# The chunk inverse on four quadrants of the array, with the product taken as P times (I + L)

## The chip, the cores and the metric

The kernel runs on one core of a Trainium2 chip. The metric is the device time of one execution in microseconds, as the median of several runs. The kernel before takes 3919.32 us (three runs, 3917.12 to 3922.36).

## The reference

A gated delta-rule attention layer (2 sequences of 1024 tokens, hidden size 256, 16 key heads and 32 value heads of 128, chunks of 64 tokens) is followed by a mixture of 64 experts, with layer norms around both. What matters here is the attention's inverse of a lower triangular matrix, one 64x64 matrix for each sequence, value head and chunk:

```
A  = -(einsum('bhnid,bhnjd->bhnij', k_beta, kc) * decay) * strict     # strictly lower triangular, 64 x 64
Tm = solve_triangular(eye - A, eye, lower=True, unit_diagonal=True)   # (I - A)^-1
u  = einsum('bhnij,bhnjv->bhniv', Tm, v_beta)
kcd = einsum('bhnij,bhnjd->bhnid', Tm, k_beta * exp(gc))
# then a scan over the chunks: v_new = u - kcd @ S; out = (q*exp(g)) @ S + attn @ v_new; S = S*exp(g_last) + ...
```

As A is nilpotent, the inverse is the product (I + A)(I + A^2)(I + A^4) ... (I + A^32): each round squares A and multiplies the running product P by one more factor.

## The kernel before, in words

`delta_rule` (lines 332 to 1119) takes nearly the whole span. It loops over 16 head pairs (one key head with its two value heads) and in each over 8 blocks of 128 tokens, that is 128 passes of a loop body. A block has two chunks (p), two sequences (b) and two value heads (u): eight 64x64 matrices. Value head u lies on partitions 64u to 64u+63, in SBUF and PSUM. Each engine has its own body with its work written out by hand in a fixed order, and waits for the others by semaphores; an engine does its instructions strictly in that order. TensorE (PE) makes the inverse of the next block, m = n+1, in between the state work of the present one: projections, gram matrices, the two chunk steps st and st+1 (`keys_state`, `values`, `core`, `grow`, `turn_core`, `project_out`).

An fp32 product is two weight loads and two matmul instructions in the trace, so eight products of 64x64 are 16 instructions. The tile `rounds` holds for each matrix L (the power of A), U (its transpose) and PROD (the running product). `turn_u` (L535) makes U by a product with the identity. `first_round` (L549) makes L^T U and U^T L. `next_round` i = 2 to 4 (L558) makes eight products with U and PROD side by side as a 128-column moving operand (L569) and eight that square L (L546); round 5 makes P L and L^2, round 6 P L alone (L572). Every product of value head u has its rows and its columns in the half u of the array: two of the four 64x64 quadrants are used. After a round ScalarE (ACT) copies U and L out of PSUM (`take_ul`, L762, two copies of 256 elements), and VectorE (DVE) adds the old P to P L (`take_p`, L893) before the next round can begin. In round 1 GpSimd (POOL) makes P = I + U (`first_product`, L1064).

The order on DVE (L954) and ACT (L808) decides who waits for whom. In each body DVE does `make_r`, `make_l`, `take_p` 2, `convolve` 0, `update`, `take_p` 3, `make_r`, `convolve` 1, `take_p` 4, `silu`, `gate`, `convolve` 2, `take_p` 5, `convolve` 3, `update`, `add_y`, `take_ssq`, `gate`, `take_p` 6. `convolve(n+2, t)` (L841, three instructions) waits for a tap of ACT, and ACT makes the taps of t = 0 and 1 in `take_raw(n+2, 0)`, after `core_squares(st)` (L775), and those of t = 2 and 3 in `take_raw(n+2, 1)` (L716), after the copies of round 4.

Of the kernel before, what the change touches and what calls it, by code (L numbers as in the profile page):

```python
# [12 lines left out]
P = 128  # L13
# [318 lines left out]
def delta_rule(nc, io, k, pairs):  # L332
# [7 lines left out]
    with ExitStack() as ctx:  # L340
        def sb(name, shape, dt=F32):
            return ctx.enter_context(nc.sbuf_tensor(name, shape, dt))

        bank = [ctx.enter_context(nc.psum_tensor(f"bank{i}", [P, 512], F32)) for i in range(8)]
# [25 lines left out]
        rounds = sb("rounds", [P, 2, 2 * B, 3, C])  # L370
        L_, U_, PROD = 0, 1, 2
# [24 lines left out]
            projected_kq projected_v projected_z ssq_summed grammed turned u_turned squared powered  # L396
# [3 lines left out]
            hist_done kq_squared rn_ready diffed dec_args qg_ready cols_ready q_steps p1_ready  # L400
            s_decayed f_steps f_ready u_copied""")
# [82 lines left out]
        def _(pe):  # L484
# [49 lines left out]

            def turn_u(m):  # L535
                before, this = in_register(pe, 5 * m + 1), in_register(pe, m + 1)
                ready()
                pe.wait_ge(s["ul_out"], before)
                pe.wait_ge(s["p_out"], before)
                pe.wait_ge(s["l_ready"], this)  # L540
                tiles(2 * B, lambda i, h: te.matmul(bank[4][h, i * P:i * P + C], rounds[h, 0, i, L_], k.ident[h, h],
                                                    start=True, stop=True)).then_inc(s["u_turned"], 1)

            def square_l(w):

                return tiles(2 * B, lambda j, h: te.matmul(bank[5][h, j * C:(j + 1) * C], rounds[h, w, j, U_], rounds[h, w, j, L_],  # L546
                                                           start=True, stop=True))

            def first_round(m):  # L549

                this = in_register(pe, m + 1)
                ready()
                pe.wait_ge(s["u_out"], this)
                tiles(2 * B, lambda j, h: te.matmul(bank[4][h, j * P:j * P + C], rounds[h, 0, j, L_], rounds[h, 0, j, U_],
                                                    start=True, stop=True))
                square_l(0).then_inc(s["squared"], 1)

            def next_round(m, i):  # L558


                w = (i - 1) % 2
                this, before, powers = (in_register(pe, x) for x in (m + 1, 5 * m + i, 5 * m + i - 1))
                ready()
                pe.wait_ge(s["ul_out"], before)
                if i == 2:
                    pe.wait_ge(s["p1_ready"], this)
                pe.wait_ge(s["p_out"], powers)
                if i < 5:
                    mm = tiles(2 * B, lambda j, h: te.matmul(bank[4][h, j * P:(j + 1) * P], rounds[h, w, j, L_], rounds[h, w, j, U_:],  # L569
                                                             start=True, stop=True))  # L570
                else:
                    mm = tiles(2 * B, lambda j, h: te.matmul(bank[4][h, j * P + C:(j + 1) * P], rounds[h, w, j, L_],  # L572
                                                             rounds[h, w, j, PROD], start=True, stop=True))
                mm.then_inc(s["powered"], 1)
                if i < 6:
                    square_l(w).then_inc(s["squared"], 1)
# [8 lines left out]
            def values(st, n, slot):  # L585
                this, powers, cores = in_register(pe, st + 1), in_register(pe, 5 * n + 6), in_register(pe, st + 1)
# [67 lines left out]
            first_round(0)  # L654
# [5 lines left out]
            for i in range(2, 7):  # L660
                next_round(0, i)
            sum_squares(1)

            def body(pair, rr, n, odd, crossing, last):
# [15 lines left out]
                first_round(m)  # L680
# [3 lines left out]
                next_round(m, 2)  # L684
# [4 lines left out]
                next_round(m, 3)  # L689
                keys_state(st + 1, slot + 1)  # L690
                project(rr2, V_ + 1, 1, 1, "projected_v")
                next_round(m, 4)
# [6 lines left out]
                next_round(m, 5)  # L699
# [6 lines left out]
                next_round(m, 6)  # L706
# [6 lines left out]
        def _(act):  # L713
# [44 lines left out]
            def take_u(m):  # L758
                act.wait_ge(s["u_turned"], m + 1)
                a.copy(rounds[:, 0, :, U_], bank[4][:].rearrange("p (b x) -> p b x", b=2 * B)[:, :, 0:C]).then_inc(s["u_out"], 1)  # L760

            def take_ul(m, i):  # L762
                act.wait_ge(s["squared"], 5 * m + i)
                if i == 2:
                    act.wait_ge(s["p1_ready"], m + 1)
# [3 lines left out]
                mm.then_inc(s["ul_out"], 1)  # L769
# [28 lines left out]
            take_ul(0, 1)  # L798
            token_major(0, 0, 1)
            take_raw(1, 1)  # L800
            for i in range(2, 6):
                take_ul(0, i)
# [5 lines left out]
            def body(pair, rr, n, odd, crossing, last):  # L808
# [4 lines left out]
                take_ul(m, 1)  # L813
# [4 lines left out]
                take_ul(m, 2)  # L818
                token_major(m, q, 1)
                core_scaled(st)  # L820
                take_ul(m, 3)
                tanh_conv(n + 2, 0)
                take_ul(m, 4)
                take_raw(n + 2, 1)
                take_values(st + 1)
                take_ul(m, 5)
# [11 lines left out]
        def _(dve):  # L838
# [40 lines left out]
            def make_l(m, q):  # L879
# [3 lines left out]
                for p in range(2):  # L883
                    for b in range(B):
                        i = p * B + b
                        mm = v.scalar_tensor_tensor(out=rounds[:, 0, i, L_], in0=bank[3][:, i * P:i * P + C], scalar=l_scale[:, p, b:b + 1],
# [6 lines left out]
            def take_p(m, i, q):  # L893
                dve.wait_ge(s["powered"], 5 * m + i - 1)
                if i < 5:
                    dve.wait_ge(s["u_copied"], 4 * m + i)
                out = inv[:, 2 * q:2 * q + 2].rearrange("p s b x -> p (s b) x") if i == 6 else rounds[:, i % 2, :, PROD]
                v.tensor_tensor(out, bank[4][:].rearrange("p (b x) -> p b x", b=2 * B)[:, :, C:], rounds[:, (i - 1) % 2, :, PROD],  # L898
                                ALU.add).then_inc(s["p_out"], 1)
# [37 lines left out]
            v.memset(credits[:, 5:6], 0.0).then_inc(s["p_out"], 1)  # L937
# [7 lines left out]
            make_l(0, 0)  # L945
            for t in range(4):
                convolve(1, t)
            for i in range(2, 7):
                take_p(0, i, 0)
# [4 lines left out]
            def body(pair, rr, n, odd, crossing, last):  # L954
# [28 lines left out]
        def _(pool):  # L983
# [80 lines left out]
            def first_product(m):  # L1064
                pool.wait_ge(s["p_out"], 5 * m + 1)
                pool.wait_ge(s["u_out"], m + 1)
                mm = g.tensor_tensor(rounds[:, 1, :, PROD], rounds[:, 0, :, U_], k.ident_half[:].unsqueeze(1).broadcast_to([P, 2 * B, C]), ALU.add)
                mm.then_inc(s["p1_ready"], 1)

# [645 lines left out]
```

## Time and profile before

| | |
|---|---|
| median of 3 runs | 3919.32 us |
| profiled execution, its own time | 3914.27 us |
| its span | 3912.5 us |
| PE busy | 3557.6 us (91%) |
| DVE, ACT, POOL busy | 2157.9, 1862.6, 1857.3 us |
| granted TensorE clock, mean | 0.938 |
| one block in the middle (gram to gram) | 25.35 us |

Times in the rows are microseconds from the span's start unless marked ns. A matmul's end is modelled and matmuls overlap, so the time that a group of matmuls takes is read from its start to the start of the next group. PE is busy through the whole of the attention; the other engines are idle for a good part of every block.

### The profile page before, as it was taken

How to read it: one execution, taken by the hardware profiler on the slowest of the kernel's cores; microseconds unless marked ns; L12 is line 12 of the kernel's file. 1: busy time of each engine (PE TensorE's matmuls, PEld its weight loads, DVE VectorE, ACT ScalarE, POOL GpSimd, SP SyncE). 2: the span in 40 equal slices, each digit the busy share in tenths (PEclk: the TensorE clock that was granted, in tenths of full speed). 3: DMA queues.
4: the chain of work that ended last, by engine and by line, in shares of the span. 5: the costliest groups of instructions: out<-in, count | busy, mean ns of one | idle time of the engine just before them, and what ended most of it. 6: DMA issues, size and time to landing. Idle time of an engine off the chain costs nothing. (4 is left out here: it accounts for less than half of the span.)

```text
span 3912.5 us, 130075 instructions
## 1 busy us (share of the span) xinstructions
PE 3557.6 (91%) x47040; PEld 2834.0 (72%) x47040; DVE 2157.9 (55%) x5571; ACT 1862.6 (48%) x5771; POOL 1857.3 (47%) x4112
## 2 busy tenths in 40 slices
PE   2799999999999999999999999999999999956671
PEld 2687878787787878787878787877878787843560
DVE  2455655565555655565556555655556555667114
ACT  2455555555555555555555555555555555551000
POOL 1354445444454445444544454444544454440673
PEclk8899999999999999999999999999999999977555
DMA  9101010101010001011010101010100000001555
GB/s 117 37 16 25 16 29 17 27 14 25 20 25 16 25 21 22 19 22 24 16 25 17 29 17 28 13 25 20 25 16 25 21 22 21 20 19 27 129 132 113
DMA packets 113998, 124.76 MB, mean 32 GB/s; under 512 B 17140, under 2 KB 105684, under 8 KB 113236
## 3 DMA queue, kind: packets, MB, share of 16 engines
q1 hardware_dynamic: 107608, 113.78, 13.3%
q0 software_dynamic: 6144, 7.09, 1.2%
q8 instruction: 230, 3.77, 0.4%
q14 instruction: 16, 0.13, 0.0%
HBM read 103.00 MB, written 17.01 MB: 31 GB/s over the span
## 5 line engine op out<-in xcount | busy, mean ns | idle before, releaser
L898 DVE TENSOR_TENSOR rounds<-bank,rounds 128x256 f32<-128x256 f32 x516 | 218.2, 423 | 1064.2 <-ACT rounds L767 1063.3
L847 DVE SCALAR_TENSOR_TENSOR conv<-raw,conv_w,conv 128x256 f32<-128x256 f32 x1560 | 751.2, 482 | 47.2 <-ACT conv L725 10.1
L491 PE MATMUL bank<-xT,w_proj 128*128 (+1 forms) x2080 | 585.6, 405 | 45.3 <-DMA w_proj<-in_w_proj 45.3
L1080 POOL TENSOR_TENSOR core_ms<-core_ss,q_scale 128x2 f32<-128x2 f32 x256 | 50.4, 197 | 914.2 <-ACT squares L778 914.0
L491 PEld LDWEIGHTS bank<-xT,w_proj 128*128 128x128 f32 x2080 | 361.9, 194 | 121.1 <-issue 67.5
L1074 POOL TENSOR_TENSOR state_d<-state,s_dec 128x512 f32<-128x512 f32 x256 | 266.6, 1041 | 364.8 <-DVE state L918 350.8
L569 PE MATMUL bank<-rounds 64*64 64x128 f32 x6192 | 422.1, 275 | 4.2 <-DVE rounds L898 4.2
L569 PEld LDWEIGHTS bank<-rounds 64*64 64x64 f32 x6192 | 328.6, 132 | 111.2 <-issue 111.2
L546 PE MATMUL bank<-rounds 64*64 64x64 f32 x10320 | 407.3, 218 | 0.0
L752 ACT ACTIVATE vb<-bank,v_scale 128x128 f32<-128x128 f32 x516 | 163.7, 373 | 457.5 <-PE bank L522 453.5
L546 PEld LDWEIGHTS bank<-rounds 64*64 64x64 f32 x10320 | 373.8, 135 | 0.0
L767 ACT COPY rounds<-bank 128x256 f32<-128x256 f32 x516 | 189.9, 368 | 326.2 <-PE bank L546 322.6
L1022 POOL TENSOR_TENSOR rn<-ssq,pow_half 128x8 f32<-128x8 f32 x130 | 212.9, 1638 | 190.2 <-DVE ssq L876 190.2
L729 ACT ACTIVATE th<-conv 128x512 f32<-128x512 f32 x260 | 163.5, 629 | 282.9 <-DVE conv L847 282.9
L784 ACT ACTIVATE core_n<-bank,core_f 128x128 f32<-128x128 f32 x512 | 165.3, 387 | 256.0 <-POOL core_f L1088 256.0
L632 PE MATMUL bank<-w_out,gated 128*128 128x256 f32 x1024 | 272.4, 388 | 7.3
L491 PE MATMUL bank<-xT,w_z 128*128 (+1 forms) x1032 | 278.3, 392 | 0.0
L768 ACT COPY rounds<-bank 128x256 f32<-128x256 f32 x645 | 242.7, 376 | 25.3 <-PE bank L546 16.8
L725 ACT ACTIVATE conv<-raw,conv_w 128x256 f32<-128x256 f32 x520 | 236.1, 501 | 8.4
L905 DVE SCALAR_TENSOR_TENSOR r<-bank,ks_scale,vb 128x128 f32<-128x128 f32 x512 | 154.9, 344 | 151.1 <-PE bank L582 151.1
L1086 POOL TENSOR_TENSOR core_rs<-core_var,pow_half 128x2 f32<-128x2 f32 x256 | 212.4, 830 | 21.3
L1060 POOL TENSOR_TENSOR qg<-kkq,e_blk 128x128 f32<-128x128 f32 x516 | 219.1, 456 | 0.0
(280 smaller groups left out, 7190.7 us busy)
## 6 DMA issues: line engine op xcount, KB each, us to landing
e_blk<-e_rows SPq DMA_DIRECT2D x260, 128.0 KB, 3.9
g_blk<-g_rows SPq DMA_DIRECT2D x262, 64.0 KB, 3.0
w_gate_up<-in_w_gate_up SPq DMA_DIRECT2D x64, 192.0 KB, 2.9
w_proj<-in_w_proj SPq DMA_DIRECT2D x17, 512.0 KB, 4.0
table<-zeros_wide SPq DMA_DIRECT2D x32, 262.0 KB, 9.5
part<-table SPq DMA_DIRECT2D x32, 256.0 KB, 10.4
w_down<-in_w_down SPq DMA_DIRECT2D x16, 384.0 KB, 5.2
w_z<-in_w_proj SPq DMA_DIRECT2D x17, 256.0 KB, 3.0
```

The lines of the kernel that those rows point to most:

```text
L491: mm = te.matmul(bank[bk][:, place * 2 * BLK:(place + 1) * 2 * BLK], w, k.xT[:, kt, bass.ds(rr * 2, 2)].rearrange("p c b i -> p b c i"), s ...
L546: return tiles(2 * B, lambda j, h: te.matmul(bank[5][h, j * C:(j + 1) * C], rounds[h, w, j, U_], rounds[h, w, j, L_], start=True, stop=True))
L569: mm = tiles(2 * B, lambda j, h: te.matmul(bank[4][h, j * P:(j + 1) * P], rounds[h, w, j, L_], rounds[h, w, j, U_:], start=True, stop=True))
L632: mm = te.matmul(bank[2][:, 0:H], gated[:, u].rearrange("p b i -> p (b i)"), w_out[:, u], start=(u == 0), stop=(u == 1))
L725: a.activation(conv[:, t], raw[:, t, :, 0:BLK], ACT.Copy, scale=conv_w[:, t, 0:1]).then_inc(s["tap_in"], 1)
L768: mm = a.copy(rounds[:, i % 2, :, L_], bank[5][:, 0:2 * B * C].rearrange("p (b x) -> p b x", b=2 * B))
L847: v.scalar_tensor_tensor(out=conv[:, t], in0=raw[:, t, :, w:w + BLK], scalar=conv_w[:, t, w:w + 1], in1=conv[:, t], op0=ALU.mult, op1=ALU. ...
L898: v.tensor_tensor(out, bank[4][:].rearrange("p (b x) -> p b x", b=2 * B)[:, :, C:], rounds[:, (i - 1) % 2, :, PROD], ALU.add).then_inc(s[" ...
L1022: g.tensor_tensor(rn[:].rearrange("p k s b -> p (k s b)"), ssq[:].rearrange("p k s b -> p (k s b)"), k.pow_half[:], ALU.pow).then_inc(s["r ...
L1060: mm = g.tensor_tensor(qg[:, 2 * q + p, b], twice(kkq[:, q, b, p, 2]), e_blk[:, :, b, p * C:(p + 1) * C], ALU.mult)
L1074: g.tensor_tensor(f(state_d), f(state), s_dec[:, slot].rearrange("p b u -> p (b u)").unsqueeze(2).broadcast_to([P, 2 * B, D]), ALU.mult).t ...
L1086: g.tensor_tensor(core_rs[:], core_var[:], k.pow_half[:, 0:B], ALU.pow).then_inc(s["f_steps"], 1)
```

## The change

All three products of a round (U, L and the new P) are now 64-column products of their own. The second sequence's result (b = 1) goes to the other half of PSUM partitions and to another bank, so that the four quadrants of the array take one product each; from round to round that matrix changes halves. The addition of P is moved into the weights: DVE makes `plus_one` = L + I from the copied L (`add_one`), and P (I + L) comes out of PSUM finished. One ACT copy of 768 elements a partition takes U, L and P out together (`take_round`, rounds 1 to 4; two copies of 256 after round 5). POOL's `first_product` goes. PE waits for U and L of the round before at the start of a round, and for `one_added` ahead of the third product; round i needs `add_one(m, i - 1)`.

```diff
-        rounds = sb("rounds", [P, 2, 2 * B, 3, C])
-        L_, U_, PROD = 0, 1, 2
+        rounds = sb("rounds", [P, 2, B, 2, 3, C])
+        plus_one = sb("plus_one", [P, B, 2, C])
+        U_, L_, PROD = 0, 1, 2
...
+            def units(fn):
+                for p in range(2):
+                    for u, b in ((0, 0), (1, 1), (1, 0), (0, 1)):
+                        mm = fn(b, p, u)
+                return mm
...
-            def next_round(m, i):
+            def a_round(m, i):
...
-                pe.wait_ge(s["ul_out"], before)
-                if i == 2:
-                    pe.wait_ge(s["p1_ready"], this)
-                pe.wait_ge(s["p_out"], powers)
+                if i == 1:
+                    pe.wait_ge(s["u_out"], this)
+                else:
+                    pe.wait_ge(s["ul_out"], before)
+
+                def product(out, left, right):
+                    def one(b, p, u):
+                        h = (u + (i - 1) * b) % 2
+                        o = (h + b) % 2
+                        return te.matmul(rounds_out[u_half(o), b, p, out], left(b, p, u_half(h)), right(b, p, u_half(h)), start=True, stop=True)
+                    return units(one)
...
                 if i < 5:
-                    mm = tiles(2 * B, lambda j, h: te.matmul(bank[4][h, j * P:(j + 1) * P], rounds[h, w, j, L_], rounds[h, w, j, U_:],
-                                                             start=True, stop=True))
...
+                    product(U_, at(L_), at(U_))
                 if i < 6:
-                    square_l(w).then_inc(s["squared"], 1)
+                    product(L_, at(U_), at(L_))
+                ready()
+                pe.wait_ge(s["one_added"], ones)
+                plus = lambda b, p, h: plus_one[h, b, p]
+                mm = product(PROD, plus, (lambda b, p, h: k.ident_half[h]) if i == 1 else at(PROD))
+                mm.then_inc(s["squared" if i < 6 else "inverted"], 1)
...
-            def take_ul(m, i):
+            def take_round(m, i):
                 act.wait_ge(s["squared"], 5 * m + i)
...
                 if i < 5:
-                    a.copy(rounds[:, i % 2, :, U_], bank[4][:].rearrange("p (b x) -> p b x", b=2 * B)[:, :, 0:C]).then_inc(s["u_copied"], 1)
-                mm = a.copy(rounds[:, i % 2, :, L_], bank[5][:, 0:2 * B * C].rearrange("p (b x) -> p b x", b=2 * B))
+                    a.copy(rounds[:, i % 2].rearrange("p b s w x -> p b (s w x)"), pair_bank[:, :, 0:6 * C]).then_inc(s["ul_out"], 1)
...
+            def add_one(m, i):
+                if i == 0:
+                    dve.wait_ge(s["l_ready"], m + 1)
+                else:
+                    dve.wait_ge(s["ul_out"], 5 * m + i)
+                v.tensor_tensor(plus_one[:].rearrange("p b s x -> p (b s) x"), rounds[:, i % 2, :, :, L_].rearrange("p b s x -> p (b s) x"),
+                                k.ident_half[:].unsqueeze(1).broadcast_to([P, 2 * B, C]), ALU.add).then_inc(s["one_added"], 1)
...
                 make_r(st, slot)
                 make_l(m, q)
-                take_p(m, 2, q)
+                add_one(m, 0)
                 convolve(n + 2, 0)
+                add_one(m, 1)
                 update(st, False)
-                take_p(m, 3, q)
+                add_one(m, 2)
                 make_r(st + 1, slot + 1)
                 convolve(n + 2, 1)
-                take_p(m, 4, q)
+                add_one(m, 3)
                 silu(n + 2, 0, odd)
                 gate(st, odd, 0)
                 convolve(n + 2, 2)
-                take_p(m, 5, q)
+                add_one(m, 4)
                 convolve(n + 2, 3)
                 update(st + 1, last)
                 add_y(st, 2 * rr)
+                add_one(m, 5)
                 take_ssq(n + 2)
                 gate(st + 1, odd, 1)
-                take_p(m, 6, q)
+                take_inverse(m, q)
```

PE's and ACT's own orders keep their places: each `next_round(m, i)` becomes `a_round(m, i)`, each `take_ul(m, i)` becomes `take_round(m, i)`.

## Rows read from the trace of the kernel before

**Rows 1.** Page, part 1: busy time, share and instructions of each engine.

```profile
PE 3557.6 (91%) x47040; PEld 2834.0 (72%) x47040; DVE 2157.9 (55%) x5571; ACT 1862.6 (48%) x5771; POOL 1857.3 (47%) x4112
```

**Rows 2.** Timeline of PE, one block: start, duration, engine, line, operation, count, idle before.

```profile
2073.75 1.05 PE L513 MATMUL bank<-kkq 128*128 128x128 f32 x8
2074.73 0.66 PE L582 MATMUL bank<-state,kkq 128*64 128x128 f32 x8
...
2078.88 0.68 PE L554 MATMUL bank<-rounds 64*64 64x64 f32 x16
2079.40 0.63 PE L546 MATMUL bank<-rounds 64*64 64x64 f32 x16
2079.96 0.66 PE L600 MATMUL bank<-state,qg 128*64 128x128 f32 x8
...
2081.72 1.09 PE L569 MATMUL bank<-rounds 64*64 64x128 f32 x16
...
2083.20 0.71 PE L615 MATMUL bank<-vt,kdec 64*128 64x128 f32 x8
...
2086.39 0.66 PE L582 MATMUL bank<-state,kkq 128*64 128x128 f32 x8
...
2088.04 1.09 PE L569 MATMUL bank<-rounds 64*64 64x128 f32 x16
...
2089.43 0.61 PE L591 MATMUL bank<-r,inv 64*64 64x128 f32 x8
...
2091.20 0.68 PE L572 MATMUL bank<-rounds 64*64 64x64 f32 x16
...
2092.28 0.66 PE L600 MATMUL bank<-state,qg 128*64 128x128 f32 x8
...
2096.02 1.10 PE L504 MATMUL bank<-ones_col,sq 128*64 128x1 f32 x32
...
2099.10 1.05 PE L513 MATMUL bank<-kkq 128*128 128x128 f32 x8
```

**Rows 3.** Timeline of ACT in the same block.

```profile
2080.08 0.37 ACT L767 COPY rounds<-bank 128x256 f32<-128x256 f32 x1 [1.49 <-PE bank L546]
...
2081.25 0.28 ACT L778 ACTIVATE squares<-bank 128x128 f32<-128x128 f32 x1 [0.53 <-PE bank L605]
...
2082.38 0.91 ACT L725 ACTIVATE conv<-raw,conv_w 128x256 f32<-128x256 f32 x2
...
2090.38 0.60 ACT L721 COPY raw<-bank 128x512 f32<-128x512 f32 x1
```

**Rows 4.** Timeline of DVE in the same block.

```profile
2075.55 0.61 DVE L905 SCALAR_TENSOR_TENSOR r<-bank,ks_scale,vb 128x128 f32<-128x128 f32 x2 [0.73 <-PE bank L582]
...
2083.73 0.42 DVE L898 TENSOR_TENSOR rounds<-bank,rounds 128x256 f32<-128x256 f32 x1 [6.47 <-ACT rounds L767]
2084.07 1.52 DVE L847 SCALAR_TENSOR_TENSOR conv<-raw,conv_w,conv 128x256 f32<-128x256 f32 x3
2085.50 0.74 DVE L918 TENSOR_TENSOR state<-bank,state_d 128x256 f32<-128x256 f32 x2
```

**Rows 5.** Timeline of all engines ahead of the loop, where waits lie open.

```profile
132.53 0.91 ACT L725 ACTIVATE conv<-raw,conv_w 128x256 f32<-128x256 f32 x2
...
133.07 2.96 DVE L847 SCALAR_TENSOR_TENSOR conv<-raw,conv_w,conv 128x256 f32<-128x256 f32 x6 [5.63 <-ACT conv L725]
...
139.35 0.42 DVE L898 TENSOR_TENSOR rounds<-bank,rounds 128x256 f32<-128x256 f32 x1
139.88 0.88 PEld L569 LDWEIGHTS bank<-rounds 64*64 64x64 f32 x16 [3.27 <-issue]
```

**Rows 6.** Busy time by stretch: length, PE, PEld, DVE, ACT, POOL, granted clock, DMA, GB/s.

```profile
2017.40:2020.30 2.90, 0.00 (x0) 0.00 (x0) 0.91 (x2) 0.00 (x0) 1.87 (x10) 0.79 0.35 90
2020.30:2025.90 5.60, 5.58 (x24) 4.43 (x24) 1.71 (x7) 1.15 (x4) 2.37 (x6) 0.50 0.18 37
...
2073.75:2099.10 25.35, 25.29 (x358) 20.43 (x357) 15.11 (x42) 13.80 (x43) 12.68 (x30) 1.00 0.05 16
```

More of the change, by code:

```diff
@@ L342, in sb @@
             return ctx.enter_context(nc.sbuf_tensor(name, shape, dt))
-        bank = [ctx.enter_context(nc.psum_tensor(f"bank{i}", [P, 512], F32)) for i in range(8)]
+        bank = [None if i in (4, 5) else ctx.enter_context(nc.psum_tensor(f"bank{i}", [P, 512], F32)) for i in range(8)]
+        pair_bank = ctx.enter_context(nc.psum_tensor("pair_bank", [P, 2, 512], F32))
+        rounds_out = pair_bank[:, :, 0:6 * C].rearrange("p b (s w x) -> p b s w x", s=2, w=3)
         w_proj = sb("w_proj", [P, KT, Z_, P])
@@ L533, in ready @@
                 pe.wait_ge(s["started"], 1)
-            def turn_u(m):
-                before, this = in_register(pe, 5 * m + 1), in_register(pe, m + 1)
-                ready()
-                pe.wait_ge(s["ul_out"], before)
[L539 to L542, printed above, removed]
@@ L551, in first_round @@
                 this = in_register(pe, m + 1)
                 ready()
[L553 to L556, printed above, removed]
-            def next_round(m, i):
+                if not at_start(m):
+                    pe.wait_ge(s["p_out"], in_register(pe, m))
@@ L561, in next_round @@
+                pe.wait_ge(s["l_ready"], this)
+                for b in range(B):
+                    for p in range(2):
+                        for u in range(2):
+                            h = u_half(u)
+                            mm = te.matmul(rounds_out[h, b, p, U_], rounds[h, 0, b, p, L_], k.ident[h, h], start=True, stop=True)
+                mm.then_inc(s["u_turned"], 1)
+            def a_round(m, i):
                 w = (i - 1) % 2
-                this, before, powers = (in_register(pe, x) for x in (m + 1, 5 * m + i, 5 * m + i - 1))
+                this, before, ones = (in_register(pe, x) for x in (m + 1, 5 * m + i - 1, 6 * m + i))
@@ new lines, in a_round @@
+                at = lambda what: lambda b, p, h: rounds[h, w, b, p, what]
+                if i < 5:
+                    product(U_, at(L_), at(U_))
+                if i < 6:
+                    product(L_, at(U_), at(L_))
[4 more added lines that the diff above has]
+                mm.then_inc(s["squared" if i < 6 else "inverted"], 1)
@@ L585, in values @@
             def values(st, n, slot):
-                this, powers, cores = in_register(pe, st + 1), in_register(pe, 5 * n + 6), in_register(pe, st + 1)
+                this, powers, cores = in_register(pe, st + 1), in_register(pe, n + 1), in_register(pe, st + 1)
                 ready()
@@ L885, in make_l @@
                         i = p * B + b
-                        mm = v.scalar_tensor_tensor(out=rounds[:, 0, i, L_], in0=bank[3][:, i * P:i * P + C], scalar=l_scale[:, p, b:b + 1],
+                        mm = v.scalar_tensor_tensor(out=rounds[:, 0, b, p, L_], in0=bank[3][:, i * P:i * P + C], scalar=l_scale[:, p, b:b + 1],
                                                     in1=dec[:, 0, p, b], op0=ALU.mult, op1=ALU.mult)
@@ L891, in make_l, with take_inverse @@
                                 dec[:, 1].rearrange("p s b x -> p (s b) x"), ALU.mult).then_inc(s["attn_ready"], 1)
[L893 to L899, printed above, removed]
+            def add_one(m, i):
+                if i == 0:
+                    dve.wait_ge(s["l_ready"], m + 1)
+                else:
+                    dve.wait_ge(s["ul_out"], 5 * m + i)
+                v.tensor_tensor(plus_one[:].rearrange("p b s x -> p (b s) x"), rounds[:, i % 2, :, :, L_].rearrange("p b s x -> p (b s) x"),
+                                k.ident_half[:].unsqueeze(1).broadcast_to([P, 2 * B, C]), ALU.add).then_inc(s["one_added"], 1)
+            def take_inverse(m, q):
+                dve.wait_ge(s["inverted"], m + 1)
+                v.tensor_copy(inv[:, 2 * q:2 * q + 2].rearrange("p s b x -> p b s x"), rounds_out[:, :, :, PROD]).then_inc(s["p_out"], 1)
             def make_r(st, slot):
@@ L945, in _ @@
             make_l(0, 0)
+            add_one(0, 0)
             for t in range(4):
                 convolve(1, t)
-            for i in range(2, 7):
-                take_p(0, i, 0)
+            for i in range(1, 6):
+                add_one(0, i)
+            take_inverse(0, 0)
             silu(1, 0, 1)
```

62 lines of the change are left out of this document (22 added, 40 removed).

## The prediction

> **What bounds the kernel now.** The page's first part shows PE busy for 91% of the span and no other engine above 55% [rows 1]. PE's timeline through one block (2073.75 to 2099.10, 25.35 us) says more: each group starts where the one before it ends, without a stall [rows 2], and the table by stretch has PE busy for 25.29 of those 25.35 us at clock 1.00 [rows 6]. So a block is as long as PE's own work. The timelines of ACT and DVE show the opposite: DVE sat idle for 6.47 us ahead of one `take_p` [rows 4], ACT for 1.49 us ahead of a copy [rows 3]. What PE saves is gained, 128 times, as long as nothing that PE waits for comes late; and a wait of PE costs its full length, since its order is fixed and everything behind the wait stands still.
>
> **PE's own work.** Eight 64-column products are 16 instructions and take 0.56 us to the start of the next group (2079.40 to 2079.96), some 0.47 of streaming and 0.09 to 0.15 of change-over; that is 29 ns an instruction, with two quadrants at work [rows 2]. Round 1 takes 1.08 us (2078.88 to 2079.96), round 2 1.48 (2081.72 to 2083.20), round 3 the same, round 4 1.39 (2088.04 to 2089.43), round 5 1.08 (2091.20 to 2092.28) [rows 2]. Does the array take four products at once? No row shows it. Two halves by columns (L582, L600) and two by rows (L615) do run side by side: eight instructions in 0.66 to 0.71, where the whole array needs 0.98 for eight (2073.75 to 2074.73) [rows 2]. So 16 instructions take between 0.235 us (twice as fast as now) and 0.47 (as now). I take 0.25: the products differ in quadrant and in bank, and rows and columns each separate already. Then rounds 1 to 3 take 3 x 0.25 + 0.15 = 0.90 us each, round 4 0.75, round 5 0.65, and round 6 saves 0.22. `turn_u` stays on two quadrants. Saved a block: 0.18 + 0.58 + 0.58 + 0.64 + 0.43 + 0.22 = 2.63 us, 337 us in 128 blocks. That is the gain if nothing else changes.
>
> **ACT, DVE, POOL.** A copy of 256 elements takes 0.37 us, one of 512 0.60 [rows 3]; so one of 768 takes 0.83, an estimate by the same slope. It replaces two copies. DVE gets six `add_one` of 0.42 (as `take_p`, same size) [rows 4] and one copy, counted as much, for five additions: some 0.8 us more in a block where it worked 15.11 of 25.35 us [rows 6]. POOL loses an operation that PE met without waiting. Busy time decides none of this; I price it at nothing, covered by the idle time of these engines, except where it lies on one of the three chains below.
>
> **What PE now waits for.** Before, `take_p(i)` was needed by round i + 1; now `add_one(i - 1)` is needed inside round i, a third product further on. On DVE, `add_one` 1 stands behind `convolve` 0, `add_one` 3 behind `convolve` 1, `add_one` 4 behind `convolve` 2. A convolution occupies DVE for 1.43 us (2084.07 to 2085.50) and starts only when ACT has made its tap. I go through the block on the old time scale.
>
> *Round 2.* Round 1 starts at 2078.88 and ends 0.18 earlier than before, so `core` starts at 2079.78 and ACT's squares at 2081.07 (1.29 after it, as 2079.96 to 2081.25). The taps begin 1.13 later (2081.25 to 2082.38) at 2082.20 [rows 2, 3]; DVE starts to convolve 0.54 after that (132.53 to 133.07) [rows 5], at 2082.74, is free at 2084.17, and ends `add_one` 1 at 2084.59. PE starts 0.11 later (139.77 to 139.88) [rows 5]: 2084.70. PE itself gets to that product at 2081.72 - 0.18 + 0.50 = 2082.04. Stall: 2.66 us. Queued behind it are `grow`, the V projection and all else of PE. The round ends at 2085.10, where before it was 2083.20.
>
> *Round 3.* `add_one` 2 follows `update`, which follows `grow`; it is done when U and L are, within 0.1 us. `keys_state` starts at 2085.10 + 3.19 - 0.58 = 2087.71 (before 2086.39).
>
> *Round 4.* `make_r` starts 0.82 us after `keys_state` (2074.73 to 2075.55) and takes 0.61 [rows 2, 4]; then 1.43 for `convolve` 1, 0.42, 0.11: the third product starts at 2091.10. PE is there at 2087.71 + 1.65 + 0.50 = 2089.86. Stall: 1.24 us. The round ends at 2091.40 (before 2089.43).
>
> *Round 5.* ACT copies 0.68 us after the start of a last group of 0.47 (2079.40 to 2080.08) [rows 2, 3], so 0.46 after one of 0.25: 2091.56. About 0.72 us later it is free for `take_raw` 1 (0.60), then tap and DVE 0.54, 1.43, 0.42, 0.11: 2095.40. PE is there at 2091.40 + 1.77 + 0.25 = 2093.42. Stall: 1.98 us. `core` of the second step starts at 2095.80 (before 2092.28).
>
> From there to the next gram it is 6.82 us as before (2092.28 to 2099.10) [rows 2]; `add_one` 5 comes in time, as nothing new stands ahead of it, and of round 6's 0.22 I count nothing, since `project_out` behind it waits for DVE's last `gate`. The block ends 3.52 us later than before: 28.87 us. So the saving is there, and 5.88 us of stalls with their restarts eat it. 128 x 3.52 = 451 us.
>
> **The clock.** After 2.90 us without PE work the granted clock was 0.50, the lower level (1.2 GHz), for 5.60 us [rows 6], in which PE did what takes 2.80 at full clock. Stalls of 2.66 and 1.98 us come near that idle time, every block. The price is between 0 and 2.8 us a block; I take 1.4, half, as the stalls are shorter: 179 us.
>
> **Sum.** The profiled execution took 3914 us by its own time, 5 us under the median of the runs: 3914 + 451 + 179 = 4544, about 4540 us.
>
> **Rivals.**
> A. *The array gives no more than now.* Instructions start no closer than 29 ns whatever the quadrants. For it: even 32 instructions with a single moving column take 1.10 us with the tail of the last [rows 2], no less than with 64. Against: those two also load 64 columns of weights each, which may be what takes the time. Then round 1 takes 3 x 0.47 + 0.15 = 1.56 us and `core` starts 0.66 later than in the forecast, round 2's third product adds 0.22, round 3 0.66, the third products of rounds 4 and 5 0.22 each: 1.98 us a block, 253 us: about 4795 us. Chance 0.22. The Trainium skill (TensorE: Matmul & The Clock Gate, "Wait — 56ns, not 53.3ns?") states a floor of about 25 ns from start to start however small the product; by it 16 instructions would take 0.40, and the sum, an estimate, would be about 4715 us. No row here goes below 29 ns, so the trace neither bears the floor out nor breaks it.
> B. *The stalls don't come; faster.* The place is DVE's queue at `add_one` 1, 3, 4. If the sums are there when U and L are done, PE saves 2.63 us a block: 3914 - 337 = 3577 us. It decides at 2082.04 in round 2: `add_one` 1 would have to be 2.66 us earlier. For it: DVE was idle for 6.47 us there, and the copied L is ready in time. Against: DVE does not go past `convolve` 0, whose tap ACT makes only after `core`. Chance 0.09.
> C. *The clock stays at its upper level*: 3914 + 451 = 4365 us. For it: 2.66 us is less than 2.90 [rows 6]. It is the lower end of the forecast, not a case of its own.
> D. *The clock is low for most of each block.* With twice the price of rows 6 (5.6 us) it is 3914 + 451 + 717 = 5080 us. Chance 0.06.
>
> **How the numbers follow.** Forecast (stalls, four quadrants at work, clock between C's and the whole price) 0.63, between 4365 and 4365 + 358 = 4723, and 25 us less for quadrants at 0.235; A 0.22; B 0.09; D 0.06. A range of 4340 to 4850 leaves out B, D and the part of A that meets a low clock, 0.2 in all. Within 0.2% (8 us) of 3919 is about what a measurement can't tell from no change; no case lies there. Faster 0.09, same 0.01, slower 0.90.
>
> **What would show it.** PE's third products of rounds 2, 4 and 5 should wait for DVE, some 2.7, 1.2 and 2.0 us, in nearly all blocks, and the same product of rounds 1, 3 and 6 not; ahead of `add_one` 1 on DVE a convolution, not a copy, should end last. The 15 groups of 16 instructions of a block's rounds should show 0.25 us from start to start (A: 0.47). A block should take about 29 us at full clock, with stretches at 0.50 in many. It is wrong if DVE reaches `add_one` 1 before `core` is done, or if PE's waits sum to under 2.6 us a block.

## The result, and the profile after

The changed kernel takes 4695.4 us (median of four runs, 4692.33 to 4698.69) against 3919.6 us: a ratio of 1.198, 95% interval 1.196 to 1.200. It is slower, as forecast, and 155 us above the predicted time, inside the range. The profiled execution has a span of 4691.4 us at a mean granted clock of 0.887, where before it was 3912.5 us at 0.938. The page's first part, in the order of [rows 1]:

```profile
PE 3544.5 (76%) x55296; PEld 2708.0 (58%) x55296; DVE 2282.7 (49%) x5828; ACT 1986.6 (42%) x5384; POOL 1757.9 (37%) x3982
```

PE has 8256 more matmul instructions, 64 for each of 128 blocks and 64 ahead of the loop, and yet it is busy for less time; its share falls from 91 to 76%. The loss shows as idle time. PE's timeline shows where, in a block without a stretch of lower clock (columns as in [rows 2]):

```profile
314.67 1.05 PE L518 MATMUL bank<-kkq 128*128 128x128 f32 x8
...
319.81 0.69 PE L575 MATMUL pair_bank<-rounds 64*64 64x64 f32 x32
320.32 0.41 PE L575 MATMUL pair_bank<-ident_half,plus_one 64*64 64x64 f32 x16
320.67 0.66 PE L611 MATMUL bank<-state,qg 128*64 128x128 f32 x8
...
322.42 0.69 PE L575 MATMUL pair_bank<-rounds 64*64 64x64 f32 x32
325.64 0.46 PE L575 MATMUL pair_bank<-rounds,plus_one 64*64 64x64 f32 x16 [2.52 <-DVE plus_one L910]
...
327.74 0.69 PE L575 MATMUL pair_bank<-rounds 64*64 64x64 f32 x32
328.25 0.41 PE L575 MATMUL pair_bank<-rounds,plus_one 64*64 64x64 f32 x16
328.59 0.66 PE L593 MATMUL bank<-state,kkq 128*64 128x128 f32 x8
...
330.24 0.69 PE L575 MATMUL pair_bank<-rounds 64*64 64x64 f32 x32
331.92 0.53 PE L575 MATMUL pair_bank<-rounds,plus_one 64*64 64x64 f32 x16 [0.98 <-DVE plus_one L910]
...
334.15 0.46 PE L575 MATMUL pair_bank<-rounds 64*64 64x64 f32 x16
336.36 0.46 PE L575 MATMUL pair_bank<-rounds,plus_one 64*64 64x64 f32 x16 [1.75 <-DVE plus_one L910]
...
343.57 1.05 PE L518 MATMUL bank<-kkq 128*128 128x128 f32 x8
```

Round 1 takes 0.86 us (319.81 to 320.67) where it took 1.08 [rows 2], and 32 instructions are through in 0.51. Rounds 1 and 3 run without a wait. In rounds 2, 4 and 5 the third product waits for DVE. The number in brackets counts from the modelled end of the group before; from the moment PE could have started (0.51 after a group of 32, 0.29 after one of 16) the delays are 2.71, 1.17 and 1.92 us. The block is 28.90 us long, against 25.35. The table of PE's waits (us in total, times, longest) shows the same over the whole run:

```profile
PE pair_bank L575 <- DVE plus_one L910: 681.6, 386, 4.0
PE bank L518 <- issue: 135.4, 36, 4.6
```

386 is three waits in each of 128 blocks and two ahead of the loop. In the kernel before, the second line was this:

```profile
PE bank L513 <- issue: 47.1, 15, 3.4
```

These are gaps ahead of `gram`, the first group of a block, which no engine releases. PE's loop over 16 head pairs jumps back 15 times, and the inner loop in it (three turns of two blocks) jumps back 32 times; before, each of the 15 outer jumps had a gap and no inner one. ACT and DVE in the same block, as in [rows 3, 4]:

```profile
320.80 0.80 ACT L776 COPY rounds<-pair_bank 128x768 f32<-128x768 f32 x1 [1.29 <-PE pair_bank L575]
321.95 0.28 ACT L789 ACTIVATE squares<-bank 128x128 f32<-128x128 f32 x1 [0.35 <-PE bank L616]
...
323.09 0.91 ACT L736 ACTIVATE conv<-raw,conv_w 128x256 f32<-128x256 f32 x2
```

```profile
323.63 1.53 DVE L858 SCALAR_TENSOR_TENSOR conv<-raw,conv_w,conv 128x256 f32<-128x256 f32 x3 [5.06 <-ACT conv L736]
325.07 0.42 DVE L910 TENSOR_TENSOR plus_one<-rounds,ident_half 128x256 f32<-128x256 f32 x1
...
329.92 1.52 DVE L858 SCALAR_TENSOR_TENSOR conv<-raw,conv_w,conv 128x256 f32<-128x256 f32 x3
331.36 0.42 DVE L910 TENSOR_TENSOR plus_one<-rounds,ident_half 128x256 f32<-128x256 f32 x1
```

The copy that `add_one` 1 needs is done at 321.60, and the sum itself takes 0.42 us. But DVE stands idle for 5.06 us ahead of `convolve` 0, then convolves, and begins the sum at 325.07, with no idle time between the two. So the sum is late because of its place in DVE's order; the experiments put this to the test.

The next block has the same waits and a stretch of lower clock. First PE's timeline, then the table by stretch (columns as in [rows 6]):

```profile
354.54 0.46 PE L575 MATMUL pair_bank<-rounds,plus_one 64*64 64x64 f32 x16 [2.52 <-DVE plus_one L910]
354.93 0.77 PE L626 MATMUL bank<-vt,kdec 64*128 64x128 f32 x8
355.63 2.07 PE L496 MATMUL bank<-xT,w_proj 128*128 128x256 f32 x4
...
359.62 1.13 PE L496 MATMUL bank<-xT,w_proj 128*128 128x256 f32 x4
```

```profile
314.67:343.57 28.90, 23.37 (x422) 18.18 (x420) 16.14 (x44) 14.77 (x40) 12.00 (x29) 1.00 0.12 34
351.84:354.54 2.70, 0.18 (x14) 0.07 (x5) 1.79 (x4) 1.02 (x3) 1.11 (x3) 1.00 0.24 80
355.63:357.63 2.00, 2.00 (x6) 1.17 (x4) 1.09 (x3) 1.78 (x7) 1.00 (x1) 0.50 0.00 0
359.62:360.68 1.06, 1.06 (x7) 0.68 (x5) 0.85 (x3) 0.36 (x1) 0.00 (x0) 1.00 0.00 0
```

The clock is still 1.00 in the stall; about a microsecond after PE is back it falls to 0.50 (1.2 GHz), and the V projection takes 2.00 us where the same work takes 1.06 at 1.00. This block takes 30.39 us (343.57 to 373.96). Of 128 blocks 15 are free of such stretches; before it was 113.

### The profile page after: what moved, and what is told of

Same layout as the page of the kernel before. It is cut to its first block and busy times, and to the rows that moved or that the text cites. A ratio compares the mean times of both kernels' runs of the same rounds, so it can differ in the third digit from the quotient of the medians.

```text
span 4691.4 us, 146070 instructions
## 1 busy us (share of the span) xinstructions
PE 3544.5 (76%) x55296; PEld 2708.0 (58%) x55296; DVE 2282.7 (49%) x5828; ACT 1986.6 (42%) x5384; POOL 1757.9 (37%) x3982
## 5 line engine op out<-in xcount | busy, mean ns | idle before, releaser
L575 PE MATMUL pair_bank<-rounds,plus_one 64*64 64x64 f32 x10320 | 303.8, 233 | 681.6 <-DVE plus_one L910 681.6
L575 PEld LDWEIGHTS pair_bank<-rounds,plus_one 64*64 64x64 f32 x10320 | 234.3, 140 | 744.7 <-issue 744.7
L776 ACT COPY rounds<-pair_bank 128x768 f32<-128x768 f32 x516 | 412.1, 799 | 591.2 <-PE pair_bank L575 591.2
L575 PEld LDWEIGHTS pair_bank<-rounds 64*64 64x64 f32 x18576 | 350.4, 142 | 211.6 <-issue 211.6
L575 PE MATMUL pair_bank<-rounds 64*64 64x64 f32 x18576 | 441.5, 233 | 3.0 <-ACT rounds L776 3.0
L934 DVE TENSOR_TENSOR state<-bank,state_d 128x256 f32<-128x256 f32 x480 | 181.3, 419 | 319.6 <-PE bank L626 319.6
L910 DVE TENSOR_TENSOR plus_one<-rounds,ident_half 128x256 f32<-128x256 f32 x774 | 327.5, 423 | 7.6 <-ACT rounds L776 6.0
L518 PE MATMUL bank<-kkq 128*128 128x128 f32 x1032 | 174.6, 324 | 135.4 <-issue 135.4
L518 PEld LDWEIGHTS bank<-kkq 128*128 128x128 f32 x1032 | 163.2, 232 | 154.4 <-issue 149.7
L643 PEld LDWEIGHTS bank<-w_out,gated 128*128 128x128 f32 x1024 | 204.8, 210 | 80.4 <-issue 49.5
```

The lines of the kernel that those rows point to most:

```text
L518: mm = te.matmul(bank[3][:, i * P:(i + 1) * P], kkq[:, q, b, p, 0:2].rearrange("p u i -> p (u i)"), kkq[:, q, b, p, 1:3], start=True, stop ...
L575: return te.matmul(rounds_out[u_half(o), b, p, out], left(b, p, u_half(h)), right(b, p, u_half(h)), start=True, stop=True)
L643: mm = te.matmul(bank[2][:, 0:H], gated[:, u].rearrange("p b i -> p (b i)"), w_out[:, u], start=(u == 0), stop=(u == 1))
L776: a.copy(rounds[:, i % 2].rearrange("p b s w x -> p b (s w x)"), pair_bank[:, :, 0:6 * C]).then_inc(s["ul_out"], 1)
L910: v.tensor_tensor(plus_one[:].rearrange("p b s x -> p (b s) x"), rounds[:, i % 2, :, :, L_].rearrange("p b s x -> p (b s) x"), k.ident_hal ...
L934: mm = v.tensor_tensor(state[:, :, u], bank[bk][:, 0:B * D].rearrange("p (b d) -> p b d", b=B), state_d[:, :, u], ALU.add)
```

## The experiments

**add1_first: one sum moved.** Theory: DVE's order makes the stalls.

```diff
                 add_one(m, 0)
-                convolve(n + 2, 0)
                 add_one(m, 1)
+                convolve(n + 2, 0)
```

> One line moves: add_one 1 ahead of convolve 0 on DVE; everything else is the changed kernel. Theory (DVE's order makes the stalls): round 2's third product no longer waits 2.5 us; add_one 2, which still stands behind update and so behind convolve 0, becomes late by about 0.9 us in round 3; the stalls of rounds 4 (1.0) and 5 (1.75) stay. A block at full clock goes from 28.85 to about 27.2 us (205 us in 128 blocks), and half-clock time falls with the longest stall, about 90 us more: 4400 us (4330 to 4490). Rival 1 (PE waits there for the copied L, and the trace names DVE only because it came last by a little): the stall stays above 2 us and the time within 30 us of 4695. Rival 2 (the stalls move on undiminished, since the taps set the block): round 3 stalls 2.5 us and the time stays within 30 us of 4695.

Measured: 4304.5 us (4257.4 to 4317.4). PE's timeline in a block at full clock, third products of rounds 2 to 5:

```profile
340.46 0.41 PE L575 MATMUL pair_bank<-rounds,plus_one 64*64 64x64 f32 x16
...
343.82 0.46 PE L575 MATMUL pair_bank<-rounds,plus_one 64*64 64x64 f32 x16 [0.62 <-DVE plus_one L910]
...
347.54 0.46 PE L575 MATMUL pair_bank<-rounds,plus_one 64*64 64x64 f32 x16 [0.98 <-DVE plus_one L910]
...
351.93 0.46 PE L575 MATMUL pair_bank<-rounds,plus_one 64*64 64x64 f32 x16 [1.81 <-DVE plus_one L910]
```

The wait of round 2 is gone, round 3 has one of 0.62 us (0.9 expected), the other two are as they were. Both rivals fall. A block takes 26.94 us (27.2 expected). The time is 26 us below the expected range and 95 below its middle. The shorter block is some 33 us of that (0.26 in each of 128); the rest was not separated, but 53 blocks are free of the lower clock instead of 15.

**sums_first: all sums out from behind the convolutions.**

```diff
                 add_one(m, 0)
-                convolve(n + 2, 0)
                 add_one(m, 1)
                 update(st, False)
                 add_one(m, 2)
+                convolve(n + 2, 0)
                 make_r(st + 1, slot + 1)
-                convolve(n + 2, 1)
                 add_one(m, 3)
+                convolve(n + 2, 1)
+                add_one(m, 4)
                 silu(n + 2, 0, odd)
                 gate(st, odd, 0)
                 convolve(n + 2, 2)
-                add_one(m, 4)
...
-                tanh_conv(n + 2, 0)
                 take_round(m, 4)
+                tanh_conv(n + 2, 0)
```

> The sums are moved out from behind the convolutions: DVE does add_one 1, update, add_one 2, convolve 0, make_r, add_one 3, convolve 1, add_one 4, then the rest; ACT copies round 4 ahead of the tanh of the first two taps' tiles. PE's code is that of the changed kernel. Theory (order alone makes the loss): no third product stalls over 0.3 us; a block at full clock takes 28.85 - 2.52 - 0.98 - 1.75 = 23.6 us (22.7 if nothing comes late), under the 25.36 of before; half-clock time nearly goes; the loop-back gaps stay at some 36 x 3.4 us. 3914 + 128 x (23.6 - 25.36) + 88 = 3777 us (3650 to 3900): faster than the kernel before. Rival 1 (the form P(I + L) itself costs the time, since each round now holds copy, sum and product in a row): stalls of the same size with ACT or DVE, above 4300 us. Rival 2 (the tail of the block on DVE becomes the bound, convolve 0 and 1 being later): a block of 25 to 26 us, 3900 to 4050 us.

Measured: 3983.9 us (ratio to before 1.018, 1.016 to 1.021). I had expected it faster than the kernel before, and it is not. From PE's waits:

```profile
PE bank L518 <- issue: 183.5, 47, 4.7
PE bank L611 <- ACT vt L784: 106.1, 128, 0.9
...
PE pair_bank L575 <- DVE plus_one L910: 32.3, 128, 4.0
```

The sums cost 32 us instead of 682, so that part of the theory stands, and rival 1 falls. The time lies in rival 2's range, but its block of 25 to 26 us is not there. Two things ate the rest. The second step's `core` now waits 0.83 us in each block for a copy that stands behind a tanh and the raw copy on ACT, so a block at full clock takes 24.23 us. And a gap stands ahead of `gram` after every jump back, 47 of them (15 outer and 32 inner), though PE's code is that of the changed kernel; 73 of 128 blocks have stretches at 0.50.

**two_quadrants: the new form on two quadrants.** It tells what the quadrants alone are worth.

```diff
-                        h = (u + (i - 1) * b) % 2
-                        o = (h + b) % 2
+                        h = o = u
```

> Each product of the changed kernel stays on its own half (two diagonal quadrants, as before the change); P(I + L), the copies, the sums and every order stay. Theory (four quadrants do halve a group): a group of 16 instructions takes 0.47 us from start to start instead of 0.25; core comes 0.45 later in round 1 and with it the taps and the stall's end, round 3 and the third products add theirs: about 2 us a block, 255 us: 4950 us (4870 to 5020). Rival 1 (the stalls set the block, and quadrants lie in their shadow): within 40 us of 4695. Rival 2 (four quadrants give nothing): the same time and the same 0.25 from start to start.

Measured: 5065.2 us, a ratio of 1.296 to before, 370 us above the changed kernel. A group of 16 now takes 0.49 us from start to start. Rivals 1 and 2 fall. It is 45 us above the range: some of the longer groups lies in the stalls (the waits for sums fall from 682 to 547 us), but no block is free of the lower clock any more (clock 0.876). In the loop PE works for 773 us at 0.50, against 554 in the changed kernel; half of the difference, 110 us, is an estimate of what the clock adds to the 370.

**filled: is it the clock?** Idle time filled with work that nobody needs.

```diff
+                for j in range({2: 17, 4: 6, 5: 12}.get(i, 0)):
+                    te.matmul(pair_bank[:, j % 2, 6 * C:512], k.ident[:], k.ident[:], start=True, stop=True)
                 ready()
                 pe.wait_ge(s["one_added"], ones)
```

> The changed kernel with idle PE time filled: ahead of the waits of the third products of rounds 2, 4 and 5 stand 17, 6 and 12 extra 128-column products into unused PSUM columns (0.12 us each, 2.1, 0.7 and 1.5 us), whose results nobody reads. Theory (the clock falls because of the idle time, and costs about 1.9 us a block): the waits shrink by what the filler takes, the ends of the rounds stay, half-clock stretches nearly go inside the blocks, and a block takes 28.9 us throughout: 3914 + 447 + 88 (loop-back gaps) = 4450 us, with gaps growing by the longer code up to 4500 (4420 to 4530): more work, less time. Rival (the rest above 28.85 a block is waiting and knock-on, not the clock): within 40 us of 4695, or above by the filler.

Measured: 4909.1 us. A miss of sizing: an extra fp32 product is two instructions of 0.12 us, not one, so the filler was twice as long as the stalls. PE's timeline in round 2 of one block:

```profile
470.87 4.06 PE L584 MATMUL pair_bank<-ident 128*128 128x128 f32 x34
```

It settles nothing on the clock, and was run again with half of it, as unrolled_filled. Its loop code on PE is the longest of all, and each of the 32 inner jumps has a gap.

**unrolled: PE's inner loop written out.** Only PE's code changes its form, not its order.

```diff
-                with eng.Fori(0, NB // 2 - 1) as r2:
-                    for odd in range(2):
-                        body(pair, 2 * r2 + odd, pair * NB + 2 * r2 + odd, odd, False, False)
+                for rr in range(NB - 2):
+                    body(pair, rr, pair * NB + rr, rr % 2, False, False)
```

> The changed kernel with PE's inner loop (three turns of two blocks) written out, so that PE jumps back only once per pair of heads, 15 times; the order and the work of every engine stay. Theory (the larger loop body makes PE wait for its own code at the inner jumps): the gaps ahead of gram that no engine releases go from 36 to 15, 21 x 3.6 = 76 us, and with them some half-clock stretches, about 30 us: 4590 us (4560 to 4640). Rival 1 (these gaps are something else, such as transfers of data, or come with code of any form): 36 gaps or more stay, within 20 us of 4695. Rival 2 (longer straight code is fetched too slowly as well): new gaps inside the blocks, above 4715.

Measured: 4536.9 us, 158 us under the changed kernel and 23 below the expected range. PE's waits:

```profile
PE pair_bank L579 <- DVE plus_one L914: 683.2, 386, 4.0
...
PE bank L522 <- issue: 43.2, 15, 3.2
```

The stalls are the same to 2 us; the gaps are the 15 outer ones. So the extra gaps come at the inner jumps and nowhere else. They cost 92 us of waiting (135.4 - 43.2) and, as the rest of 158, some 66 us of lower clock after them, twice what I had put there. The traces bear this out: PE works for 554 us at 0.50 in the changed kernel's loop and for 431 here, and half of the difference is 61 us.

What PE waits for in the gaps stands in the traces' DMA records, which have transfers of instructions in 16 KB pieces. Before and after the change:

```profile
q8 instruction: 230, 3.77, 0.4%
q8 instruction: 439, 7.19, 0.7%
```

In the changed kernel each of the 36 gaps has such a transfer that starts within 0.8 us of the gap's start, 0.06 us after it in the median, and `gram` begins some 2 us after its end. At the 11 inner jumps without a gap none starts in the 4 us ahead of `gram`. It is the same in the kernel before (15 of 15 gaps, and none at 32 inner jumps) and in sums_first (47 of 47 gaps).

**unrolled_filled: the same with the stalls filled.** The filler of the run above, with {2: 9, 4: 3, 5: 6}.

> As the kernel with the written-out loop, and ahead of the third products of rounds 2, 4 and 5 stand 9, 3 and 6 extra products of 128 columns into unused PSUM columns, read by nobody: 18, 6 and 12 instructions of 0.12 us, 2.2, 0.7 and 1.5 us, which is a little less than the stalls of 2.5, 1.0 and 1.75 there. Theory (the clock falls because PE is idle, which costs some 1.9 us a block): the waits shrink to some 0.3 us, the rounds end where they did, half-clock time nearly goes, a block takes 28.9 us: 3914 + 128 x (28.85 - 25.36) + about 30 = 4390 us (4365 to 4470), less than without the extra work. Rival (what is above 28.85 a block is waiting and not the clock): within 30 us of the kernel with the written-out loop alone.

Measured: 4367.5 us, 169 us faster than the kernel without the extra work. The table by stretch (1000 to 2000 us), first the written-out loop alone, then with the filler:

```profile
1000.00:2000.00 1000.00, 807.38 (x13679) 622.53 (x13679) 523.15 (x1398) 481.28 (x1301) 387.48 (x934) 0.94 0.08 19
```

```profile
1000.00:2000.00 1000.00, 956.53 (x15507) 764.02 (x15505) 546.16 (x1459) 502.45 (x1361) 408.26 (x986) 0.99 0.09 20
```

PE is busy for 957 us instead of 807, the mean clock is 0.99 instead of 0.94, and in the same 1000 us DVE and ACT do 61 and 60 more instructions of the kernel's own work. 110 blocks are free of the lower clock, against 16, and a block without it takes 28.84 us in both: the filler moves no end of a round. What it takes away is the clock's price, 169 us or 1.32 us a block.

**best: the two leftovers of sums_first mended.** On top of it, PE's loop is written out, and on ACT:

```diff
                 take_round(m, 4)
+                take_values(st + 1)
                 tanh_conv(n + 2, 0)
                 take_raw(n + 2, 1)
-                take_values(st + 1)
```

> The sums out from behind the convolutions, as in the run sums_first; besides, ACT copies the second step's values right after round 4's copy, ahead of the tanh and the raw copy, and PE's inner loop is written out. Theory: the stall of 0.87 us ahead of the second core goes (24.23 - 0.87 = 23.36 us a block), the gaps go from 47 to 15, and the half-clock stretches, which followed these two, go too: 3914 - 128 x (25.36 - 23.36) = 3658, with some restarts 3680 us (3630 to 3760), faster than the kernel before. Rival 1 (the block's tail is bound by DVE's last gate, so that what is saved earlier is waited for there): a block of 24 us or more, 3770 to 3860. Rival 2 (written-out code is fetched too slowly): above 3900.

Measured: 3764.6 us, a ratio of 0.961 (0.960 to 0.963), 5 us above the expected range. The waits for `vt` are gone, the gaps are 15. The block takes 23.93 us and not 23.36, since a third wait of ACT took the place of the second:

```profile
PE bank L640 <- ACT core_n L799: 74.1, 128, 0.6
```

That is rival 1's kind (the block's tail), with ACT and not DVE at the place.

**best_two: the same on two quadrants.**

> As the run best, but each product stays on its own half, two quadrants at work. Theory (a group of 16 takes 0.51 us on two quadrants and 0.25 on four, and nothing hides it where PE doesn't stall): 15 groups x 0.26 = 3.9 us a block, 499 us above best: 4180 us if best is at 3680 (400 to 520 above best), slower than the kernel before, so that P(I + L) pays only with four quadrants. Rival (other engines' chains set the block by now, and PE's shorter groups only wait for them): within 150 us of best.

Measured: 4027.7 us, a ratio of 1.028 (1.026 to 1.030). Round 1 in a block at full clock:

```profile
268.53 1.15 PE L578 MATMUL pair_bank<-rounds 64*64 64x64 f32 x32
269.51 0.63 PE L578 MATMUL pair_bank<-ident_half,plus_one 64*64 64x64 f32 x16
```

32 instructions take 0.98 us where four quadrants take 0.51. The quadrants are worth 263 us here, less than the 400 to 520 expected: the block goes from 26.23 to 23.93, while 15 groups by 0.235 are 3.5 us, and the rest goes into waits that longer groups hide (for ACT's `core_n` 0.6 us a block with four quadrants and 0.2 with two, for DVE's `gated` 0.3 and none). In 128 blocks 2.30 us are 294 us; best has stretches of lower clock in 32 of them and best_two in 14, which takes some of that back. P(I + L) on two quadrants is slower than the kernel before even with the sums in time.

**best_squares: the last wait.** On top of best, on ACT:

```diff
                 take_round(m, 5)
-                square_kq(n + 2, odd)
                 core_squares(st + 1)
+                square_kq(n + 2, odd)
```

> As the run best, with one step of ACT moved: the squares of the second step's core stand ahead of the squares of k and q, so they start when core ends, 0.5 us earlier. Theory (the last stall, 0.58 us ahead of the second turn_core, hangs on POOL's chain behind these squares): the stall falls to about 0.1 us, a block goes from 23.93 to 23.45 us, 61 us in 128 blocks: 3700 us (3680 to 3740). Rival (DVE's tail with add_one 5 and the last gate is just behind and takes the place of the wait): PE waits 0.4 us more ahead of round 6 or the last project_out, within 15 us of 3765.

Measured: 3679.3 us (median of five runs), a ratio of 0.9405 (0.9387 to 0.9423): 6% faster than the kernel before. PE's largest waits in the loop are now these:

```profile
PE bank L522 <- issue: 43.9, 15, 3.2
...
PE bank L647 <- DVE gated L944: 35.5, 128, 0.3
PE pair_bank L579 <- DVE plus_one L914: 32.1, 127, 4.0
```

A block takes 23.52 us (23.45 expected), 1.84 less than before, and 128 x 1.84 = 236 us is the gain measured (232).

**before_unrolled: the control.** The kernel before with PE's loop written out as above.

> The kernel before the change, with PE's inner loop written out and nothing else. Theory (its loop body is small enough that the inner jumps cost nothing: it has 15 gaps already, one per outer jump): no difference, 3915 us (3905 to 3925), 15 gaps, so that none of the gain of the run best comes from the written-out loop against the kernel before. Rival (every inner jump costs something that is not listed as a gap): 32 jumps x 0.5 to 1 us, 15 to 30 us faster.

Measured: a ratio of 0.9992 (0.9983 to 1.0001), with 15 gaps. The written-out loop gives the kernel before nothing, so nothing of the 6% is owed to it alone.

**before_padded and before_padded_out: is it the length of the loop's code?** In both, behind the K projection:

```diff
+                for j in range(128):
+                    ready()
```

> The kernel before with PE's code made longer and its work left alone: 128 further waits on a semaphore that is long set, in every block, which is about the number of instructions that the change adds to a block (55296 - 47040 matmuls in 128 blocks are 64, and as many weight loads). Theory (the gaps at the inner jumps come from the length of the loop's code): the gaps ahead of gram go from 15 to between 36 and 47, each 3.4 us and about 0.7 us of lower clock: 85 to 130 us, besides what the waits take themselves, which the kernel with the same waits and the loop written out shows. Rival (the gaps come from the stalls and the timing of the changed kernel): 15 gaps as before.

> The kernel before with the same 128 waits a block and PE's inner loop written out. Theory (length of the loop's code): 15 gaps, and a time 85 to 130 us under that of the padded kernel with the loop; against the kernel before it shows the price of the waits alone, between 0 (PE's queue runs ahead of the array) and 128 x 128 x 25 ns = 410 us. Rival (the gaps don't hang on the inner jump): the same time as the padded kernel with the loop.

Measured: 4932.8 and 4876.7 us. PE's waits, with the loop and then written out:

```profile
PE bank L591 <- issue: 685.1, 128, 5.7
PE bank L513 <- issue: 68.6, 20, 4.5
```

```profile
PE bank L595 <- issue: 672.6, 128, 5.7
...
PE bank L517 <- issue: 48.1, 15, 3.6
```

The first line of the page, for the kernel before and for the padded one with the loop:

```profile
span 3912.5 us, 130075 instructions
span 4913.0 us, 138267 instructions
```

The padding came out half as long as meant: 8192 instructions more are 64 a block, since each holds two of the waits. They start 106 ns apart (median), in one block from 1003.25 to 1010.04 us, the first of them while the array is still at work; in the mean 5.3 us of it lie open. That is 42 ns for each wait, above my upper end of 25 ns, for which no row stood. Of the 961 us that the written-out kernel takes over the kernel before, 673 are these waits, and the rest lies near what the clock costs: PE works for 648 us at 0.50 in its loop, against 47, and half of the difference is 301 us.

Five gaps are added, where 21 to 32 were expected, and they go when the loop is written out. Counted in the traces, a turn of the inner loop has 1512 PE instructions in the kernel before, 1640 here, 1776 in the changed kernel and 2056 in filled, and 0, 5, 21 and 32 of the 32 inner jumps have a gap. So longer loop code goes with more gaps. Waits for the sums don't make them: unrolled has these waits and no inner gap, sums_first hardly has them and all 32 gaps. But 1776 instructions give 18 inner gaps in add1_first, 21 in the changed kernel, 23 in two_quadrants and 32 in sums_first. What decides at which jump a gap shows stays open.

## Why the prediction was right, and what it lacked

*PE's own work.* 16 instructions at 0.25 us: right, 0.255 in the mean (0.51 for 32), and two quadrants take 0.49. Rival A is out. The Trainium skill (TensorE: Matmul & The Clock Gate, "Wait — 56ns, not 53.3ns?") states a floor of about 25 ns from start to start; the trace differs, 32 instructions in 0.51 us are 16 ns each, and the measurement decides.

*ACT and DVE.* The copy of 768 elements takes 0.80 us (0.83 estimated), `add_one` 0.42 (0.42). DVE works for 16.14 us of the block instead of 15.11; 0.8 more was estimated.

*The three chains.* Round 2: `core` to squares 1.28 us (1.29 predicted), squares to taps 1.14 (1.13), taps to DVE 0.54 (0.54), the convolution 1.44 (1.43), sum and restart 0.57 (0.53). The delays are 2.71, 1.17 and 1.92 us against 2.66, 1.24 and 1.98, and rounds 1, 3 and 6 have none. That DVE's order makes them is shown by add1_first and sums_first. Rival B needed the sums to be ready; the runs with the sums first show what it takes, and that even then other waits come up.

*The block.* 28.85 us (median of the blocks without lower clock) against 28.87. In the whole, unrolled_filled, in which the other two terms are all but gone, is 452.5 us above the kernel before; 451 were predicted.

*The clock.* 169 us, shown by unrolled against unrolled_filled; 179 were predicted by halving the price in [rows 6], a choice in the middle of 0 to 2.8 us a block, that is of 0 to 358 us; that it came within 10 us is luck. Rival C is the lower end of this and rival D twice the upper one, and both are out.

*The term that was missing.* The sum gave the change's longer PE code no price. The prediction counted the instructions added only as array time; that they lengthen the loop body that PE jumps back in was not looked at, though the line of 15 gaps ahead of `gram` was in the profile before. Twenty-one inner jumps got a gap, 158 us with the clock after them. Without them it is 3919.6 + 452 + 169 = 4541, the time forecast, and the 155 us missing are this term. The three parts, 452, 169 and 158 us, are steps along one chain of kernels and add up to the whole by construction; what the chain shows is the size of each. The Trainium skill (Runtime: NRT & Kernel Launch, "Instruction fetch mechanics") says that a taken branch to code that is not in the engine's buffer must fetch it first. The traces agree: a transfer of instructions starts with each gap, and the inner gaps end with the written-out loop. That the same PE code shows 18, 21 or 32 of them it doesn't explain.

## What to carry to other kernels

Where an engine with a fixed order gets a new product to make for PE, look first at what stands ahead of it in that order: here three sums of 0.42 us, each behind a convolution, turned a saving of 2.3 us a block (25.36 + 5.80 - 28.85) into a loss of 3.5, and moving lines, with PE's loop written out, made it a gain of 1.84. Price PE's idle time at more than its length, since the clock can fall after it (169 us here), and check a suspected clock by filling the idle time with useless work of the right size. If the changed loop grows, compare the gaps at its jump back and the instruction transfers before and after, and take the next wait for granted when one is removed: it took three rounds of moving ACT's lines until PE ran nearly without a stop.

## What the runs showed that was not expected

- No row before showed it, but four 64x64 quadrants do run at once in fp32: 32 instructions in 0.51 us, against 0.98 on two.
- Waits on a semaphore that is long set are not free on PE: 64 instructions of two waits each start 106 ns apart, and a row of them left PE idle for 5.3 us.
- A kernel got 169 us faster by more work: PE busy for 957 of 1000 us instead of 807, at a clock of 0.99 instead of 0.94.
- Gaps at PE's inner jump: none in the kernel before, 21 of 32 after the change, 32 with the same PE code and fewer stalls, each with a 16 KB transfer of instructions.
